# Turning x with VectorE blocks and SBUF transfers in the later batches of a fused layer, and a new order in its first batch

## What was changed

In batches 1 to 3 ScalarE writes the normalised x to `xm`, VectorE turns each block of 32x32 in it in one instruction (`turn`), and SyncE moves the turned blocks to their places in `xT` with 16 transfers of 256 pieces of 128 bytes each. ScalarE and VectorE then split `xT` in SBUF into its rounded part and its rest, each in one instruction, during tile 3. TensorE's transposes remain in batch 0 only. In batch 0 the down weights are loaded behind the rests of the routed weights, ScalarE squares the second half of the state before it negates the down weights and normalises batch 1 later, VectorE adds its squares in two places, and the sums over the squares go to the bank `wide[1]` and are read later. The declarations of semaphores and the renaming of the first batch's `high`, `whole` and `low` are left out below.

```diff
--- before.py
+++ after.py
@@ -88,6 +88,8 @@
         rstd = sb("rstd", [P, NT])
         offset = sb("offset", [P, NT])
         xn = sb("xn", [P, NT, H])
+        xm = sb("xm", [P, KC, NT, P])
+        xq = sb("xq", [P, KC, NT, P])
         xT_hi = [sb(f"xT_hi{p}", [P, KC, T], fp32r) for p in range(2)]
         xT_lo = [sb(f"xT_lo{p}", [P, KC, T], fp32r) for p in range(2)]
         xT = sb("xT", [P, KC, T])
@@ -143,6 +145,11 @@
         rec_ps = [proj[:, 0:H]] * (NT - 1) + [gate_ps[0][:, 0:H]]
         ffn_ps = [proj[:, H:2 * H]] * (NT - 1) + [up_ps[0][:, 0:H]]
 
+        sums_ps = wide[1]
+
+        Q = 32
+        NQB = P // Q
+
         HALF = T // 2
         HT = NT // 2
         LAST = NB - 1
...
@@ -277,6 +286,13 @@
             sp.wait_ge(mixw_steps, 6)
             sp.dma_start(table, mixw[:]).then_inc(table_stored, 16)
             for b in range(NB):
+                if b < LAST:
+                    sp.wait_ge(xq_ready, b + 1)
+                    for i in range(NQB):
+                        for c in range(NQB):
+                            sp.dma_start(xT[c * Q:(c + 1) * Q].rearrange("p k (t s) -> p (k t) s", s=P)[:, :, i * Q:(i + 1) * Q],
+                                         xq[i * Q:(i + 1) * Q].rearrange("p k t s -> p (k t) s")[:, :, c * Q:(c + 1) * Q]
+                                         ).then_inc(xT_loaded, 16)
                 for j in range(NT):
                     if j == NT - 1 and b + 2 < NB:
                         sp.wait_ge(resid_ready, b * NT + NT)
@@ -320,13 +336,13 @@
             for w in range(2 * NU):
                 rou_round(w)
             half_rstd(1)
-            nc.gpsimd.dma_start(down_hi[:], down_w).then_inc(downhi_loaded, 16)
             for w in range(2):
                 pool.wait_ge(rouneg_ready, w + 1)
                 rou_rest(w)
             for w in range(2, 2 * NU):
                 pool.wait_ge(rouneg2_ready, w - 1)
                 rou_rest(w)
+            nc.gpsimd.dma_start(down_hi[:], down_w).then_inc(downhi_loaded, 16)
             pool.wait_ge(table_stored, 16)
             for b in range(NB):
                 pick(b, 0)
...
@@ -354,14 +370,18 @@
             sc.dma_start(router_sb[:], router_w).then_inc(router_loaded, 16)
             nc.scalar.preload_act_table_set("silu_and_others")
 
-            def high(b, h):
-                sc.wait_ge(xt_ready, b * 2 + h + 1)
-                nc.scalar.activation(xT_hi[b % 2][:, :, tokens(h)], xt_ps[b][h][:].rearrange("p (k t) -> p k t", k=KC),
+            def first_high(h):
+                sc.wait_ge(xt_ready, h + 1)
+                nc.scalar.activation(xT_hi[0][:, :, tokens(h)], xt_ps[h][:].rearrange("p (k t) -> p k t", k=KC),
                                      ACT.Copy).then_inc(xhi_ready, 1)
 
-            def whole(b, h):
-                sc.wait_ge(xlo_ready, b * 2 + h + 1)
-                nc.scalar.activation(xT[:, :, tokens(h)], xt_ps[b][h][:].rearrange("p (k t) -> p k t", k=KC),
+            def high(b):
+                sc.wait_ge(xT_loaded, 16 * NQB * NQB * b)
+                nc.scalar.activation(xT_hi[b % 2][:], xT[:], ACT.Copy).then_inc(xhi_ready, 2)
+
+            def first_whole(h):
+                sc.wait_ge(xlo_ready, h + 1)
+                nc.scalar.activation(xT[:, :, tokens(h)], xt_ps[h][:].rearrange("p (k t) -> p k t", k=KC),
                                      ACT.Copy).then_inc(xT_ready, 1)
 
             def rou_negate(w):
...
@@ -430,19 +450,19 @@
             def normalise(b):
                 sc.wait_ge(offset_ready, b)
                 for j in range(NT):
-                    nc.scalar.activation(xn[:, j], x_sb[b % 2][:, j], ACT.Identity, bias=offset[:, j:j + 1],
+                    nc.scalar.activation(xm[:, :, j], x_sb[b % 2][:, j].rearrange("p (k s) -> p k s", k=KC), ACT.Identity, bias=offset[:, j:j + 1],
                                          scale=rstd[:, j:j + 1]).then_inc(xn_ready, 1)
 
             for b in range(NB):
                 if b == 0:
...
@@ -458,15 +478,14 @@
                         shared_act(0, d)
                     square(0, 0)
                     unit_act(0, 0, 0)
+                    square(0, 1)
                     sc.wait_ge(downhi_loaded, 16)
                     nc.scalar.activation(down_lo[:], down_hi[:].bitcast(fp32), ACT.Copy, scale=-1.0).then_inc(downneg_ready, 1)
-                    square(0, 1)
                     unit_act(0, 0, 1)
                     for d in range(DC):
                         gated_high(0, d)
                     for d in range(DC):
                         shared_high(0, d)
-                    normalise(1)
                 else:
                     for d in range(DC):
                         for j in range(d * HT, (d + 1) * HT):
@@ -491,17 +510,15 @@
                 unit_act(b, 1, 0)
                 take_mixedT(b, 0)
                 unit_act(b, 1, 1)
+                if b == 0:
+                    normalise(1)
                 unit_act(b, 2, 0)
                 take_mixedT(b, 1)
-                if b < LAST:
-                    high(b + 1, 0)
-                    high(b + 1, 1)
                 unit_act(b, 2, 1)
-                if b < LAST:
-                    whole(b + 1, 0)
-                    whole(b + 1, 1)
                 unit_act(b, 3, 0)
                 take_mixedT(b, 2)
+                if b < LAST:
+                    high(b + 1)
                 unit_act(b, 3, 1)
                 if b < LAST:
                     take_mixedT(b, 3)
...
@@ -532,10 +549,18 @@
                     nc.vector.tensor_scalar(xn[:, j], x_sb[0][:, j], mv[:, j, 0:1], rstd[:, j:j + 1],
                                             ALU.subtract, ALU.mult).then_inc(xn_ready, 1)
 
-            def low(b, h):
-                dve.wait_ge(xhi_ready, b * 2 + h + 1)
-                nc.vector.tensor_tensor(xT_lo[b % 2][:, :, tokens(h)], xt_ps[b][h][:].rearrange("p (k t) -> p k t", k=KC),
-                                        xT_hi[b % 2][:, :, tokens(h)].bitcast(fp32), ALU.subtract).then_inc(xlo_ready, 1)
+            def first_low(h):
+                dve.wait_ge(xhi_ready, h + 1)
+                nc.vector.tensor_tensor(xT_lo[0][:, :, tokens(h)], xt_ps[h][:].rearrange("p (k t) -> p k t", k=KC),
+                                        xT_hi[0][:, :, tokens(h)].bitcast(fp32), ALU.subtract).then_inc(xlo_ready, 1)
+
+            def low(b):
+                dve.wait_ge(xhi_ready, 2 * b + 2)
+                nc.vector.tensor_tensor(xT_lo[b % 2][:], xT[:], xT_hi[b % 2][:].bitcast(fp32), ALU.subtract).then_inc(xlo_ready, 2)
+
+            def turn(b):
+                dve.wait_ge(xn_ready, b * NT + NT)
+                nc.vector.transpose(xq[:].rearrange("p k t s -> p (k t s)"), xm[:].rearrange("p k t s -> p (k t s)")).then_inc(xq_ready, 1)
 
             def rec_high(w):
                 dve.wait_ge(rec_loaded[w], 16)
@@ -583,10 +608,11 @@
                 nc.vector.scalar_tensor_tensor(gated[:, d], gs[:, d], gnorm_sb[:, d:d + 1], state[:, d], ALU.mult,
                                                ALU.mult).then_inc(gated_ready, 1)
 
+            def pair_squares(b, d):
+                dve.wait_ge(state2_ready, (b * DC + d + 1) * SQ)
+                nc.vector.tensor_tensor((pair0, pair1)[d], state2[:, 2 * d], state2[:, 2 * d + 1], ALU.add).then_inc(pair_ready, 1)
+
             def sum_squares(b):
-                for d in range(DC):
-                    dve.wait_ge(state2_ready, (b * DC + d + 1) * SQ)
-                    nc.vector.tensor_tensor((pair0, pair1)[d], state2[:, 2 * d], state2[:, 2 * d + 1], ALU.add).then_inc(pair_ready, 1)
                 wait_apart(dve, pair_ready, b * DC + DC)
                 nc.vector.tensor_tensor(sumsq, pair0, pair1, ALU.add).then_inc(sumsq_ready, 1)
 
@@ -650,7 +676,7 @@
             def mean_square(b):
                 dve.wait_ge(sumsqps_ready, b + 1)
                 nc.vector.tensor_scalar(meansq[:].rearrange("p (h t) -> p t h", h=2),
-                                        aux[:, 0:NT].rearrange("p (t h) -> p t h", h=2), 0.25 / H, RMS_EPS, ALU.mult,
+                                        sums_ps[:, 0:NT].rearrange("p (t h) -> p t h", h=2), 0.25 / H, RMS_EPS, ALU.mult,
                                         ALU.add).then_inc(meansq_ready, 1)
 
             def mixed_low(b, j):
...
@@ -730,6 +756,7 @@
                     shared_mul(0, 1)
                     tile_stats(1, slice(HT, NT))
                     moments(1, slice(0, NT))
+                    pair_squares(0, 0)
                     coefs(0, 0)
                 else:
                     for d in range(DC):
@@ -748,42 +775,50 @@
                     gated_low(b, 0)
                     gated_low(b, 1)
                     shared_mul(b, 1)
+                    for d in range(DC):
+                        pair_squares(b, d)
                     sum_squares(b)
                     coefs(b, 0)
                     if b < LAST:
                         normal_offset(b + 1)
                 mix(b, 0, 0)
```

(77 more changed lines are left out.)

## The computation

```python
xn = layernorm(x)                                     # x: (4, 512, 256)
# recurrence
i, f, g = xn @ Wi.T, xn @ Wf.T, xn @ Wg.T
gate = sigmoid(f); v = silu(i) * (1 - gate)
o = scan over tokens of: o = gate * o + v
o = o * rsqrt(mean(o * o, channels) + 1e-5) * gnorm_w * g * sigmoid(g)
rec = o @ Wo                                          # einsum('btd,hd->bth')
# experts
probs = softmax(xn @ w_router)                        # 128 experts, the best 4
basis = silu(xn @ w_gate) * (xn @ w_up)               # 8 kinds of 128
mixed = per expert a mix of the 8 kinds, by amplitudes ** 2
ffn = sum over the 4 of weight * (mixed @ w_down)
shared = silu(xn @ shared_w_gate) * (xn @ shared_w_up) @ shared_w_down
out = x + rec + ffn + shared
```

## The kernel as it stood

| what | value |
|---|---|
| median of 3 runs | 204.21 us |
| the profiled execution | 203.63 us, span 201.8 us |
| TensorE matmuls busy | 195.4 us (97%) |
| VectorE, ScalarE, GpSimd busy | 161.3, 103.6, 87.7 us |
| granted TensorE clock | full in all 40 slices |
| chain that ended last, by engine | TensorE 78%, VectorE 8%, DMA 6%, GpSimd 3% |
| SyncE's DMA queue | 5152 packets, 5.51 MB, 8.1% of 16 engines' span |
| a store of `out`, issue to landing | 1.7 us median, 128 KB |
| a VectorE subtraction of 128x1024 in SBUF (`sha_lo`) | 1.22 us |
| first batch: VectorE ends the mixing of tile 1 (`mix(0, 1, 1)`) | 43.7 us |
| second batch: TensorE ends the first routed unit | 77.3 us |
| second batch: ScalarE starts its last routed activation | 101.65 us |

### Profiler output for the unedited kernel

One profiled execution on the slowest core, in us unless ns is written; L12 is line 12 of the kernel. 1 busy time (PEld: TensorE's weight loads), 2 busy tenths in 40 slices (PEclk: granted clock), 3 DMA queues, 4 the chain that ended last, 5 costly groups with the idle time before them and its releaser, 6 DMA issues.

```text
span 201.8 us, 3157 instructions
## 1 busy us (share of the span) xinstructions
PE 195.4 (97%) x1056; PEld 166.2 (82%) x1056; DVE 161.3 (80%) x452; ACT 103.6 (51%) x211; POOL 87.7 (43%) x94
## 2 busy tenths in 40 slices
PE   6999998999999999999999999999999999999994
PEld 6799877778898888888898888888899888888883
DVE  2899979699687897978777988897688478897774
ACT  2487996633239698126119699314417787121120
POOL 1816879870005888800003788730001787740000
PEclk9999999999999999999999999999999999999999
DMA  4999945300004000000005000000001000000001
GB/s 122 381 409 276 208 72 79 56 7 27 26 28 134 2 2 3 3 26 5 26 0 162 2 3 2 3 4 26 26 3 55 4 2 2 3 2 29 5 22 52
DMA packets 9232, 11.62 MB, mean 58 GB/s; under 512 B 3200, under 2 KB 7424, under 8 KB 9216
## 3 DMA queue, kind: packets, MB, share of 16 engines
q0 software_dynamic: 3488, 5.77, 13.6%
q1 hardware_dynamic: 5152, 5.51, 8.1%
q10 hardware_dynamic: 576, 0.14, 0.3%
HBM read 9.32 MB, written 2.10 MB: 57 GB/s over the span
## 4 chain that ended last, share of the span: by engine, by line
PE 78%; DVE 8%; DMA 6%; POOL 3%; issue 2%; ACT 2%; DVEq 0%; ACTq 0%; POOLq 0%
PE gate_ps L890 19%; PE up_ps L890 18%; PE wide L809 12%; PE proj L816 9%; PE up_ps L809 4%; PE gate_ps L809 4%; DVE mixed L647 3%; DMA mix_table<-mixw 3%; PE wide L832 3%; POOL picked L310 2%; PE up_ps L816 2%; DMA picked<-mix_table,rank 2%; DVE basis L632 2%; DMA x_sb<-x 2%; PE wide L824 1%
## 5 line engine op out<-in xcount | busy, mean ns | idle before, releaser
L310 POOL DMA_INDIRECT picked<-mix_table,rank x64 | 69.0, 1078 | 81.1 <-DVE rank L561 61.6
L424 ACT ACTIVATE act<-gate_ps 128x512 f32<-128x512 f32 x32 | 19.1, 597 | 61.4 <-PE gate_ps L890 61.3
L647 DVE SCALAR_TENSOR_TENSOR mixed<-basis,coef,mixed 128x128 f32<-128x128 f32 x112 | 39.5, 353 | 4.0
L632 DVE TENSOR_TENSOR basis<-act,up_ps 128x512 f32<-128x512 f32 x32 | 21.9, 685 | 13.3 <-ACT act L424 13.3
L890 PE MATMUL gate_ps<-rou_hi,xT_hi 128*128 128x512 f32 x64 | 26.7, 417 | 0.7 <-DVE basis L632 0.4
L890 PE MATMUL gate_ps<-rou_hi,xT_lo 128*128 128x512 f32 x64 | 25.4, 396 | 0.0
L890 PE MATMUL up_ps<-rou_hi,xT_hi 128*128 128x512 f32 x64 | 25.3, 395 | 0.0
L890 PE MATMUL up_ps<-rou_hi,xT_lo 128*128 128x512 f32 x64 | 25.3, 395 | 0.0
L890 PE MATMUL up_ps<-rou_lo,xT_hi 128*128 128x512 f32 x64 | 25.2, 393 | 0.0
L890 PE MATMUL gate_ps<-rou_lo,xT_hi 128*128 128x512 f32 x64 | 25.2, 393 | 0.0
L890 PEld LDWEIGHTS gate_ps<-rou_hi,xT_hi 128*128 128x128 f32 x64 | 12.0, 188 | 3.9 <-issue 1.3
(11 more groups left out here) (209 smaller groups left out, 466.8 us busy)
## 6 DMA issues: line engine op xcount, KB each, us to landing
rou_hi<-routed_w POOLq DMA_DIRECT2D x4, 512.0 KB, 7.4
rou_lo<-routed_w POOLq DMA_DIRECT2D x4, 512.0 KB, 8.7
out<-out_sb SPq DMA_DIRECT2D x16, 128.0 KB, 1.7
x_sb<-x SPq DMA_DIRECT2D x3, 512.0 KB, 3.8
picked<-mix_table,rank POOLq DMA_INDIRECT x64, 2.3
rec_st<-rec_w SPq DMA_DIRECT2D x3, 256.0 KB, 5.6
down_hi<-down_w POOLq DMA_DIRECT2D x1, 640.0 KB, 9.6
down_lo<-down_w POOLq DMA_DIRECT2D x1, 640.0 KB, 6.3
```

The source lines that it names most:

```text
L310: nc.gpsimd.indirect_dma_start(picked[:, j, e], None, table, bass.IndirectOffsetOnAxis(rank8[:, j, e:e + 1], 0)).then_inc(picked_loaded[j] ...
L424: nc.scalar.activation(act[u][:], gate_ps[u][:], ACT.Silu).then_inc(act_ready[u], 1)
L632: nc.vector.tensor_tensor(basis[u][:], act[u][:], up_ps[u][:], ALU.mult).then_inc(basis_ready[u], 1)
L647: nc.vector.scalar_tensor_tensor(m[:], basis[u][:, k * P:(k + 1) * P], c, m[:], ALU.mult, ALU.add).then_inc(mix_steps, 1)
```

## On the chip

The kernel now needs 0.77% more time.

The changed kernel takes 206.1 us (median of 4 runs, 205.84 to 206.53) against 204.27 us before (4 runs): ratio 1.0077, 95% interval 1.0051 to 1.0104. It is 0.8% slower. The profiled execution took 205.85 us, with a span of 204.1 us.

A forecast was written before the change was run, and what follows sets the result against it. The prediction took TensorE to bound the kernel, busy 195.4 of 201.8 us. Its sum was 204.2 - 2.6 (transposes) - 1.4 (first batch's waits) + 1.6 (first block transfer) = 201.8 us, range 199.9 to 204.8.

The forecast's parts named there:

- The saving of the transposes: Each of the three later batches loses eight TensorE transposes, 0.87 us; three times that is 2.6 us saved.
- The new order of the first batch: In the first batch, TensorE's four waits, 1.7 us, mostly vanish through moved sums, normalisation and down weights: 1.4 us saved.
- The price of the first block transfer: Batch 1's x, turned near 43.4 us, lands near 52.5 us; the first batch gives back 0.5 to 3 us, likeliest 1.6.
- The rival with slow small pieces: Packets over 70 ns each, 18 us a batch, make every batch wait about 3 us: near 207 us; slower side 0.14.
- Batches 2 and 3 hide their transfers: In batches 2 and 3, x is turned near 81 us in their period, wanted near 99; some 17 us hide transfers.

## Afterwards

### Why the prediction was wrong

**Outcome.** The forecast was 201.8 us, with a range of 199.9 to 204.8, and faster; 206.1 us was measured, 0.8% slower.

**Main cause.** In the first batch, VectorE's block turn of batch 1 starts only at 43.1 us, and its sixteen transfers, issued in a row by SyncE, have landed only at 56.3 us. ScalarE and VectorE wait for them ahead of the last activation and mixing of batch 0, and so TensorE waits too. With nothing changed but six of the sixteen issued by ScalarE, the kernel took 201.68 us (ratio to before 0.9867, against 1.0077). With batch 1 alone turned by TensorE again it took 201.33 us (0.9852). The late transfer thus costs 4.3 to 4.8 us, more than the 3 us or so that the change gains without it.

**The saving of the transposes, three times 0.87 us: right for two of three.** Eight transposes, together 0.87 us, leave each period; the two full periods measured 0.88 and 0.94 us shorter, and 203.08 - 201.33 = 1.75 us between the kernel with all batches turned by TensorE and that with batch 1 alone turned there. The third 0.87 us, in the first batch, came to nothing: with x nearly in time (two issuing queues) the kernel is at 201.68 us, against 201.33 us with TensorE's transposes kept there. A likely reason, not tested by itself, is that VectorE has the late work in that batch and got 1.24 us of turning more.

**The new order of the first batch: right in size, and as far as the traces show by luck.** 1.4 us were forecast, from TensorE's waits that should vanish; with the new order alone the kernel took 203.08 us, 0.7 to 1.6 us under before by the interval. In the changed kernel's trace those waits, 1.7 us in all, did vanish, but others took their place (for `basis` 0.8 us, for the first mixed tile 0.8, for the rest of a turned mixed tile 0.3), 1.8 us ahead of the 2.57 us hole, and the first picked coefficients reached VectorE at 30.2 us instead of 28.8. Where the gain comes from stays open.

**The price of the first block transfer: the step that failed.** It was put at 0.5 to 3 us, likeliest 1.6, with x landing near 52.5 us. Batch 0 ended 3.67 us later than before the change, and 4.11 us later than with TensorE's transposes kept for batch 1 (64.30 against 60.63 and 60.19 us). Two parts of the price were too small, and two were missing:

- The turn ended at 44.4, not 43.4 us. The new order was to free VectorE 1.5 us sooner and freed it 0.6 us sooner: the turn started at 43.1 us, and the mixing ahead of it had ended at 43.7 us before the change. The first coefficients had come 1.4 us later.
- An issue was priced at 0.47 us, from three loads of 256 KB. The sixteen block transfers took 10.55 us, 0.66 us each: 3.0 us more in all. So x landed at 56.3 us.
- Behind the landing lies a serial chain of which the forecast named only the rounding and priced nothing: rounding 1.06 us, subtraction 1.22, `basis` 0.68, mixing 1.51, so that TensorE got the mixed tile 4.7 us after the landing, at 60.93 us. It idled 2.57 us. Only the first two of these read x. The other two belong to the last tile of batch 0, whose gate product was ready at 54.0 us, and stood behind the first two by the order of the program. TensorE itself waited at most 0.3 us for x.
- The idle stretch took the granted clock from 1.00 to 0.50, and the next fifteen projections took 2.89 us where they took 1.78 us before: 1.1 us that were not thought of.

**The rival with slow small pieces: wrong in its reason.** The forecast feared 51 to 70 ns of DMA engine time for a packet of SyncE's queue, so that every batch would wait and the time be near 207 us. That this is close to the 206.1 us measured is luck: only the first batch waited, and for issue. The queue's packets rose from 5152 to 18208, its time from 8.1% of 16 engines over 201.8 us (262 us) to 13.0% over 204.1 us (425 us): 163 us for 13056 packets, 12.5 ns each. The DMA engines were 31% busy while the transfers were issued.

**Batches 2 and 3 hide their transfers: right.** ScalarE waited for a block transfer once in the whole run, in the first batch. Sixteen issues took 11.70 us from 84.7 us on, and nobody was waiting.

### What to carry to other kernels

When work moves from a full engine to a chain of turn, transfers and readers, work out the chain's end where its producer is latest, here the first batch, with the readers behind it included; steady batches with 17 us of slack say nothing about that one. Many small transfers in a row on one queue cost their issues: split them over two queues, or use the old way in the one batch that has no slack. Here the first turned +0.8% into -1.3%, the second into -1.5%. A third way was not tried: ask which work really reads what arrives late, and put the rest ahead of it in each engine's queue. With the last activation and mixing of batch 0 ahead of the rounding and the subtraction of x, the mixed tile would be ready near 57 us (an estimate from the changed kernel's trace: gate product at 54.0 us, then 0.6 us of activation, 0.7 of `basis` and 1.5 of mixing), before TensorE ends its router products at 58.4 us, and x would be split near 58.7 us, before its first product near 60.2 us. An idle stretch of TensorE may be charged twice, by its length and by the slower clock behind it.

### What was not expected of the hardware

A transfer of 32 KB in 256 pieces takes a queue 0.66 us to issue, more than a load of 256 KB (0.47 us), and ScalarE's queue keeps about the same pace (0.71 us) beside it. The Trainium skill, "DMA: Bandwidth & Descriptors", section "Issuing engines are not separate DMA queues", says that all issuing engines share the same 16 DMA engines and that several issuers only save issue time, "usually small relative to the DMA itself". The traces agree with the first part (one second issuer, DMA share 0.31 to 0.46). They differ on the size: here issue was 10.55 us of the 11.9 us from first issue to last landing, and saving part of it was worth 4.4 us, stall and clock included.

The block turn of 128x1024 elements took VectorE 1.24 us, much like its subtraction of the same size (1.22 us); the Trainium skill, "VectorE: DVE Perf Modes", section "The three transpose paths", says that this turn works in blocks of 32x32 only, which is why the program moves the blocks by transfers; no run here tests it.

The kernel before spread over 2.3 us in 17 runs on one chip (203.38 to 205.65), the one with the new order of the first batch alone over 0.7 us in 10 runs. The changed kernel with the down weights loaded ahead of the rests spread over 2.9 us in 10 runs, and its two fastest runs (204.46 and 204.52 us) are the two in which the mean granted clock stayed at 1.000 and 0.999. That the time at which the rests land makes the spread of the kernel before was not tried.
